# Three split blocks instead of two in layer three, later transposes, half sums copied by ScalarE

## The edit

The number of split blocks of a tile in layer three goes from two to three, with the slots of `split_lo_t` now two of four blocks in both layers, so that VectorE waits for the products of tile k - 2 before it fills a slot in layer three too. In the tail of layer three TensorE's transposes go from position 5 to 7 and the product for layer four from 7 to 9. The copy of the first half sum goes from VectorE to ScalarE, after the splitting of tile 6, in layers three and four.

```diff
-        SPLIT = {L2: 2, L3: 4}
+        SPLIT = {L2: 3, L3: 4}
...
         def split_lo_slot(p, k):
-            slots = 8 // SPLIT[p]
-            return split_lo_t[:, k % slots * SPLIT[p]:(k % slots + 1) * SPLIT[p], :]
+            return split_lo_t[:, k % 2 * B:k % 2 * B + SPLIT[p], :]
...
-                if at == 5:
+                if at == 7:
                     hT(3 * GROUPS + e)
-                if at == 7:
+                if at == 9:
                     pe.wait_ge(hT_ready, GROUPS + e + 1)
...
                     nc.scalar.activation(split_hi_t[:, k % 4, 0:SPLIT[p], :], ring[:, k % SLOTS, B - SPLIT[p]:B, :], ACT.Copy).then_inc(split_hi, 1)
+                    if k == TILES - 2:
+                        act.wait_ge(tile_done, ((AGG[p] - 1) * GROUPS + g) * TILES + TILES // 2)
+                        act.wait_ge(acc_free, p * GROUPS + g)
+                        nc.scalar.activation(half_t[:, :], acc_a[:, :], ACT.Copy).then_inc(half_free, 1)
...
-            def first_half(p, g):
-                dve.wait_ge(tile_done, ((AGG[p] - 1) * GROUPS + g) * TILES + TILES // 2)
-                nc.vector.tensor_copy(half_t[:, :], acc_a[:, :]).then_inc(half_free, 1)
...
                     dve.wait_ge(split_hi, ((AGG[p] - 1) * GROUPS + g) * TILES + k + 1)
-                    if p == L3:
-                        dve.wait_ge(tile_done, (GROUPS + g) * TILES + k - 1)
+                    if not (p == L2 and first and k < 2):
+                        dve.wait_ge(tile_done, ((AGG[p] - 1) * GROUPS + g) * TILES + k - 1)
                     nc.vector.tensor_tensor(split_lo_slot(p, k), ring[:, k % SLOTS, B - SPLIT[p]:B, :],
                                             split_hi_t[:, k % 4, 0:SPLIT[p], :].bitcast(F32), ALU.subtract).then_inc(split_lo, 1)
-                    if k == TILES - 2:
-                        first_half(p, g)
```

## What the kernel has to compute

```python
h = jnp.maximum(_layernorm(x, axis=-1), 0.0)
x = x + _L0_gnn_ref(h, adj, ...)      # layer one: adj @ h, then a GRU cell
h = jnp.maximum(_layernorm(x, axis=-1), 0.0)
x = x + _L1_gnn_ref(h, adj, ...)      # layer two: attention
h = jnp.maximum(_layernorm(x, axis=-1), 0.0)
x = x + _L2_gnn_ref(h, adj, weight)   # layer three
h = jnp.maximum(_layernorm(x, axis=-1), 0.0)
x = x + _L3_gnn_ref(h, adj, W)        # layer four: hyperbolic

# layer three
adj_hat = adj + jnp.eye(n, dtype=adj.dtype)
deg = jnp.sum(adj_hat, axis=1)
d_inv_sqrt = (deg + 1e-08) ** (-0.5)
support = d_inv_sqrt[:, None] * adj_hat * d_inv_sqrt[None, :]
out = jnp.matmul(jnp.matmul(support, x), weight)
return jax.nn.relu(out)

# layer four
XW = mobius_matvec(W, X)              # needs norms of X and X @ W, artanh, tanh
sq = jnp.sum(XW * XW, axis=-1, keepdims=True)
gamma = 2.0 / jnp.maximum(1.0 - sq, EPS)
nominator = A_hat @ (gamma * XW)
denominator = _clamp_abs(A_hat @ (gamma - 1.0))
...
```

## Where the time went without the edit

| what | value |
|---|---|
| time, median of 3 | 1268.63 us |
| profiled execution: its own time, its span | 1265.28 us, 1263.5 us |
| TensorE (PE) busy over the span | 1179.1 us, 93% |
| VectorE (DVE), ScalarE (ACT), GpSimd (POOL) busy | 73%, 60%, 30% |
| layer three, 790 to 980 us: PE, DVE, ACT busy | 184.19, 125.75, 107.93 us of 190 |
| same stretch: granted PE clock, DMA | 1.00, 292 GB/s at a share of 0.81 |
| layer four, 1010 to 1230 us: PE, DVE, ACT busy | 217.30, 165.24, 149.40 us of 220 |
| PE waits in 760 to 990 us | 6.0 us (7 times, longest 0.9) at the transposes for h_new, 0.9 for split_lo_t, 0.7 for agg_t |
| starts of the products of split blocks in a tile of layer three | 0.23 us apart |

### One profiled run, no edit

How to read it: one execution, slowest core, us unless ns; L and a number is a source line. 1 busy time by engine, 2 the same in 40 slices (tenths; PEclk the granted TensorE clock), 3 DMA queues, 4 the chain that set the end, 5 groups by cost and what they waited for, 6 DMA issues and landing times. The chain is left out here.

```text
span 1263.5 us, 19659 instructions
## 1 busy us (share of the span) xinstructions
PE 1179.1 (93%) x5452; PEld 710.3 (56%) x5452; DVE 919.2 (73%) x1702; ACT 763.5 (60%) x1645; POOL 383.9 (30%) x333
## 2 busy tenths in 40 slices
PE   5999999999998999999999999999999899999995
PEld 4777777777776333333333345666665556555663
DVE  5665665655656989998999965666666777777775
ACT  5866666666676556564556335555556566666663
POOL 4644444444434232332233532111112410000000
PEclk9999999999999999999999999999999999999998
DMA  9999999999999557665766657788888567777771
GB/s 324 320 371 349 342 343 350 344 332 351 349 339 352 175 170 235 205 195 192 233 199 201 198 200 278 289 292 293 292 292 295 188 239 255 272 267 270 273 264 61
DMA packets 115532, 340.74 MB, mean 270 GB/s; under 512 B 7728, under 2 KB 17200, under 8 KB 99120
## 3 DMA queue, kind: packets, MB, share of 16 engines
q1 hardware_dynamic: 108672, 337.67, 77.7%
q10 hardware_dynamic: 6832, 2.76, 0.8%
HBM read 271.19 MB, written 69.21 MB: 269 GB/s over the span
## 5 line engine op out<-in xcount | busy, mean ns | idle before, releaser
L1015 DVE TENSOR_TENSOR split_lo_t<-ring,split_hi_t 128x1024 fp32r<-128x1024 f32 (+1 forms) x128 | 231.1, 1807 | 74.0 <-ACT split_hi_t L679 54.8
L1067 DVE TENSOR_TENSOR t_lo<-t_ps,t_hi 128x512 fp32r<-128x512 f32 x256 | 171.8, 687 | 142.3 <-ACT t_hi L746 142.0
L457 PE MATMUL acc_ps<-att_p,nat_a 128*128 128x512 f32 x512 | 244.2, 614 | 21.0 <-POOL att_p L1217 11.5
L679 ACT ACTIVATE split_hi_t<-ring 128x1024 fp32r<-128x1024 f32 (+1 forms) x128 | 189.9, 1484 | 88.8 <-DMA ring<-kept 88.5
L1187 POOL TENSOR_TENSOR t_out<-t_hi,t_lo 128x512 f32<-128x512 f32 x128 | 166.9, 1307 | 195.1 <-DVE t_lo L1067 183.7
L457 PEld LDWEIGHTS acc_ps<-att_p,nat_a 128*128 128x128 f32 x512 | 91.8, 192 | 166.9 <-issue 132.7
L437 PE MATMUL t_ps<-split_hi_t,src_hi 128*128 128x512 f32 x384 | 175.5, 457 | 2.8 <-DVE split_lo_t L1015 1.8
L746 ACT ACTIVATE t_hi<-t_ps 128x512 fp32r<-128x512 f32 x256 | 148.8, 601 | 33.4 <-PE t_ps L494 30.7
L494 PE MATMUL t_ps<-ident,ring 128*128 128x128 f32 x1024 | 155.9, 276 | 8.9 <-DMA ring<-in_adj_dram 8.9
L494 PEld LDWEIGHTS t_ps<-ident,ring 128*128 128x128 f32 x1024 | 130.1, 143 | 44.5 <-issue 9.5
L1058 DVE SCALAR_TENSOR_TENSOR att_w<-t_ps,exp_ms,ring 128x512 f32<-128x512 f32 x224 | 153.2, 740 | 0.0
(11 more groups left out here) (166 smaller groups left out, 1489.7 us busy)
## 6 DMA issues: line engine op xcount, KB each, us to landing
ring<-in_adj_dram SPq DMA_DIRECT2D x128, 1024.0 KB, 7.5
ring<-kept SPq DMA_DIRECT2D x128, 1024.0 KB, 4.8
kept<-t_out SPq DMA_DIRECT2D x128, 512.0 KB, 8.2
x_all<-in_x_dram SPq DMA_DIRECT2D x8, 256.0 KB, 8.6
out_dram<-x_new ACTq DMA_DIRECT2D x8, 256.0 KB, 4.3
w_nat<-in_L_gnn_W_ih_dram ACTq DMA_DIRECT2D x1, 192.0 KB, 4.6
w_nat<-in_L_gnn_W_hh_dram ACTq DMA_DIRECT2D x1, 192.0 KB, 6.4
w_nat<-in_L_gnn_W_msg_dram ACTq DMA_DIRECT2D x1, 64.0 KB, 2.7
```

The source lines that it names most:

```text
L457: nc.tensor.matmul(acc_ps[:, :], nat_a[:, jb, :], att_p[:, jb % PBUFS, :], start=jb == 0, stop=jb == BLOCKS - 1).then_inc(att_mm, 1)
L679: nc.scalar.activation(split_hi_t[:, k % 4, 0:SPLIT[p], :], ring[:, k % SLOTS, B - SPLIT[p]:B, :], ACT.Copy).then_inc(split_hi, 1)
L1015: nc.vector.tensor_tensor(split_lo_slot(p, k), ring[:, k % SLOTS, B - SPLIT[p]:B, :], split_hi_t[:, k % 4, 0:SPLIT[p], :].bitcast(F32), AL ...
L1067: nc.vector.tensor_tensor(t_lo[:, jb % LAG, :], t_ps[jb % LAG][:, :], t_hi[:, jb % LAG, :].bitcast(F32), ALU.subtract).then_inc(lo_ready, 1)
```

## On the chip

The edit cost 1.7% of the run time.

| | median us | range, runs |
|---|---|---|
| kernel before | 1268.58 | 1266.23 to 1271.31, 4 |
| changed kernel | 1289.88 | 1288.07 to 1296.62, 4 |

The changed kernel takes 1.0172 times as long, 95% interval 1.0134 to 1.021. Its profiled execution is the longest of the four (1296.62 us; the others took 1288.07 to 1290.16), and 5.4 us of its surplus lie ahead of layer three, where the programs are alike. So the stretches inside layers three and four are compared, and the size is taken from the medians.

A forecast was written before the change was run, and what follows sets the result against it. TensorE was taken to bound layer three. Seven tails +23 us, first group less 1.4, layer four's first tiles some 3 more, a fifth off for overlap: +21 us, so 1290 us, range 1276 to 1300.

The forecast's parts named there:

- The gain: Layer three's products on TensorE: a third split block frees 0.17 us a tile, 11 us in 64 tiles.
- The wait for tile 6's low parts: TensorE at tile 6 of each layer-three group: a new stall of about 2.8 us for split_lo.
- the chain of 7.15 us: Tail of layer three: product's copy, squares, GpSimd's power, VectorE's scalars, to the end of tile 6's split_lo; 7.15 us before.
- 1.54 us of slack: Tile 6, kernel before: split_lo ends at 854.76 us, TensorE needs it at 856.30.
- The wait for agg_t: After tile 6 in each group: TensorE arrives after 5.9 us, VectorE needs about 7.8; second stall near 1.9 us.
- +23 us for seven tails: Layer three's seven tails: groups take 32 us instead of 28.7, in all 23 us more.
- 27.3 us for a group without the new waits: Layer three: a group's time before adding 4.7 us of stalls, which gives 32 us.
- the 0.85 us at the transposes: TensorE's wait per group for the normalised values, taken away by moving the transposes a tile later.
- less 1.4: First group of layer three: 1.4 us shorter, subtracted from the sum.
- some 3 us: Layer four's first tiles wait for the last tail of layer three: some 3 us more.
- 0.68 us a group: Half sums copied by ScalarE save VectorE 0.68 us, already counted in the stalls.
- a fifth: Final step of the sum: a fifth taken off because waits overlap, leaving +21 us.

## Afterwards

### Why the prediction was right, and where it missed

The forecast was 1290 us (1276 to 1300), slower; 1289.88 us were measured. The main cause of the loss is VectorE's subtraction of a third block, 1.76 instead of 1.23 us in nearly every tile of layer three: it stands in VectorE's fixed order between the pieces of the previous group's tail for which TensorE waits. With three blocks' products on TensorE, three high parts on ScalarE, the half sums on ScalarE and early transposes, but VectorE's subtraction at two blocks, the kernel took 1267.88 us; with the subtraction of all three blocks 1284.72, so 16.8 us. The second cause is that the transposes and the next product come a tile later, which adds 5.2 us to that, to 1289.88. The medians, in this order of steps from before to after: half sums on ScalarE -1.1 (no clear difference), three blocks' products on TensorE -2.7, ScalarE's longer copy +3.1, VectorE's longer subtraction +16.8, later positions +5.2, together +21.3. With the positions first and the half sums last the same sum is +12.4, +17.4 (the third block) and -8.5, so the share of the third block holds in both orders and that of the positions does not.

- The gain. The forecast had 0.17 us a tile, 11 us in all, off TensorE. A tile without a wait did shrink from 3.11 to 2.94 us, but even with nothing added to the other engines it was worth 2.7 us (1267.52 to 1264.79): TensorE came earlier to the transposes, where it waits for VectorE's normalised values, 8.3 us over seven groups against 6.0 before. That is a part of the 8 us that did not show; the traces do not explain the rest.
- The wait for tile 6's low parts. The forecast took the chain of 7.15 us, its later start and a longer subtraction, and got a wait of 2.8 us in place of 1.54 us of slack; 2.31 us were traced. In the chain's terms: TensorE came to these products 7.2 us after the start of the product for layer four, where it came 9.8 us after it before, so 2.6 us less were left (forecast 2.9); ScalarE began to copy that product 1.67 us after its start instead of 1.10, 0.6 us late (forecast some 1); and the chain from there took 7.8 instead of 7.15 us (forecast 0.58 more). Its direction was right, and the later start by itself does make it: with the positions alone moved in the kernel before, the time was 1280.97 us and this wait 1.03 us in each of the seven groups of its trace.
- What a part costs depends on the others, which the forecast did not say. Later positions cost 12.4 us in the kernel before and 5.2 us as the last step of the change. The third block, split on both engines, cost 17.2 us with early positions and the half sums on ScalarE (1267.52 to 1284.72), and 17.4 us with late positions and the half sums on VectorE (1280.97 to 1298.38). With the positions put back, the wait at tile 6 vanished, but those at agg_t (9.2 us over seven groups) and h_new (13.4 us) came in its place and a group stayed at 30.71 us, 1.6 over before. Whoever had read the forecast as "the later start is the cause" would have mended the wrong half; my own expectation of 1272 us for that kernel missed by 13 us. Why late positions cost 7.2 us less at the end is open: either the third block had already used up the same slack, or it is ScalarE's copy of the half sums, which leaves VectorE's row shorter there.
- The wait for agg_t. Forecast 1.9 us a group; 1.49 us were traced in four of the seven groups. In the other three the granted clock fell to 0.5 after the wait at tile 6, TensorE came too late to wait, and the group took as long within 0.4 us.
- The seven groups. The forecast's "+23 us for seven tails" was too large by 7 us: the mean went from 29.13 to 31.42 us, 16.0 us in all. Two terms of the sum were too dear. The waits of a group were 2.3 + 1.5 = 3.8 us instead of 4.7, 6 us over seven. And its 27.3 us for a group without the new waits is 28.7 (29.0 by the starts of the layer's product) less the 1.4 saved in the products: the 0.85 us at the transposes, which it says the change takes away, and which did go, were left in, another 6 us. Together that is 12 us, so 5 us went the other way that no term of the forecast has, and the runs do not say what they are.
- The step that failed is the first group, "less 1.4". It got 5.3 us longer. TensorE waited 3.00 and 3.05 us for low parts. In this group ScalarE and GpSimd also split the sources, all three engines work off layer two's tail, and ScalarE and VectorE now have three blocks a tile besides; the forecast gave the group no wait at all. After both waits the granted clock fell to 0.56 and 0.54, and nine products took 3.6 and 3.7 us in place of 2.07. Waits 6.1 less 1.8 before, clock 3.2, less the 1.4 saved, make 6.1 where 5.3 were measured. With early positions the group took 36.0 us all the same; with VectorE's subtraction at two blocks too it took 33.3 us, and with ScalarE's copy at two as well 30.7, so each of the two longer splits has about half.
- The last tail. Forecast "some 3 us"; 3.8 were traced (20.2 to 24.0), 0.7 with the positions back and 3.1 with the positions alone: this part is that of the positions.
- Half sums on ScalarE were counted at 0.68 us a group. They gain nothing in the kernel before (1267.52 us, within its interval of no difference), and 8.5 us in the changed one (1298.38 without them). What an engine's time is worth depends on whether others wait on its row of work.
- The sum. Before I took a fifth off, it was 23 - 1.4 + 3 = 24.6 us, beside 26.0 in the two profiled executions and 21.3 in the medians. That it came so near is in part luck: seven groups 7 us too dear, the first group 6.7 us too cheap. Nor does a trace show the overlap of waits for which the fifth was taken off, so that +21 met +21.3 is luck as well.

The Trainium skill, page "VectorE: DVE Perf Modes", section on the TRN2 errata, gives (N + 151) / 0.96 for the nanoseconds of an fp32 add of two tensors of N elements a partition. By it 1536 elements are an estimated 1757 ns, and 1024 are 1224 ns; the traces agree, with 1.76 and 1.23 us for the subtraction.

What stays open: three split blocks with the half sums on VectorE and early positions were not run, neither were late positions with two split blocks and the half sums on ScalarE, nor VectorE's subtraction at two blocks with late positions, nor another order of VectorE's pieces. The chain of engines behind the first group's second wait is read from the trace and not tested.

### What to carry to other kernels

Work moved off the busiest engine pays only where the engines that feed it have slack at the places where it waits for them: here TensorE was 93% busy and VectorE 73%, and still 0.53 us more of VectorE per tile cost 16.8 us, since VectorE goes through a fixed row of splitting and tail steps. Follow the tail's dependences once round the loop, with the start, the length and the need of each step, before a length is changed or a step put later, and do it for the first round apart. And try the parts alone and together: a part that costs 12 us by itself (the later positions) may cost 5 behind another, and one that is worth nothing today (the half sums) may be worth 8 us behind another.

### What the runs showed of the hardware that was not expected

In the changed kernel with the positions put back, the subtraction of low parts of tile 0 took 2.44 us (at 842.00 us), and the next one, of the same shape, 1.74 us (at 844.97). While the first began, GpSimd was multiplying a 128x512 tile:

```profile
841.79 1.04 POOL L1168 TENSOR_TENSOR nat_a<-y_nat,sc 128x512 f32 x1 [0.24 <-issue]
```

The changed kernel shows the same pair (2.43 us beside an operation of 1.04 us at 877.26): all six subtractions of three blocks that met this operation took 2.42 to 2.44 us, and in the kernel before all six of two blocks 1.98 to 2.00 instead of 1.23. In these groups it falls just ahead of agg_t, where TensorE waits. The Trainium skill, page "GPSIMD Engine Reference", says in its specifications that GpSimd shares its SBUF interfaces with VectorE and contends with instructions of two SBUF inputs; the trace agrees, with some 0.7 us.

TensorE's clock fell to about half after waits of 3.0 us in the first group, and nine products took 1.5 and 1.6 us more for it; over the later groups its mean was 0.98. There it fell to 0.5 after three of the seven waits at tile 6, of 2.66, 2.30 and 2.31 us, and not after the other four of 2.30 to 2.31 us, so the length of the wait alone does not decide it. In the kernel before, the first group stayed at 1.00. I had priced waits by their length alone.
